# A transformer block with ternary weights: weights loaded transposed, group sums on TensorE, maxima split by reductions

**Profile.** One profiled execution on the slowest core, in us unless ns is written; L12 is line 12 of the kernel. 1 busy time (PEld: TensorE's weight loads), 2 busy tenths in 40 slices (PEclk: granted clock), 3 DMA queues, 4 the chain that ended last, 5 costly groups with the idle time before them and its releaser, 6 DMA issues.

```text
span 171.9 us, 4581 instructions
## 1 busy us (share of the span) xinstructions
PE 157.8 (92%) x1987; PEld 133.7 (78%) x1988; DVE 124.7 (73%) x209; ACT 111.9 (65%) x169; POOL 81.0 (47%) x90
## 2 busy tenths in 40 slices
PE   7969999977979999999997799999999999999991
PEld 2548688855847768889986589898778899989991
DVE  1161999998999899999989994176526567573653
ACT  3228999998666746881886417677995553863740
POOL 5235069149932664004059650730488513777521
PEclk9999999999999999999999699999999999999998
DMA  4999920330000000000000000000010001000101
GB/s 142 379 349 385 380 100 4 91 160 0 6 4 0 4 0 4 0 0 4 0 0 4 2 4 0 0 4 0 4 65 0 4 2 61 0 0 4 61 0 61
DMA packets 7115, 9.82 MB, mean 57 GB/s; under 512 B 820, under 2 KB 5812, under 8 KB 6968
## 3 DMA queue, kind: packets, MB, share of 16 engines
q1 hardware_dynamic: 6392, 9.18, 15.4%
q10 hardware_dynamic: 704, 0.36, 0.7%
HBM read 8.49 MB, written 1.06 MB: 56 GB/s over the span
## 4 chain that ended last, share of the span: by engine, by line
PE 68%; ACT 15%; DVE 11%; issue 4%; DVEq 0%
PE PS L1437 17%; PE PS L1446 7%; PE PS L1336 5%; PE PS L1277 5%; ACT probs L523 4%; PE PS L1427 4%; PE PS L1407 4%; DVE nparts L888 4%; PE PS L1344 4%; PE PS L1381 4%; PE PS L1320 3%; PE PS L1354 3%; ACT wsign L559 2%; PE PS L1456 2%; DVE nsplit L897 1%
## 5 line engine op out<-in xcount | busy, mean ns | idle before, releaser
L1437 PE MATMUL PS<-h2p,wguT 128*128 128x256 f32 x256 | 33.3, 286 | 0.2
L1437 PEld LDWEIGHTS PS<-h2p,wguT 128*128 128x128 f32 x256 | 31.4, 191 | 1.0 <-issue 0.5
L888 DVE TENSOR_REDUCE nparts<-PS 128x6 f32<-128x768 f32 x32 | 29.1, 951 | 3.1 <-PE PS L1362 3.1
L523 ACT ACTIVATE probs<-PS 128x768 f32<-128x768 f32 x32 | 24.2, 817 | 6.2 <-PE PS L1390 4.2
L539 ACT ACTIVATE sg<-PS 128x512 f32<-128x512 f32 x16 | 9.5, 594 | 14.4 <-PE PS L1437 14.4
L303 POOL TENSOR_SCALAR_AFFINE_SELECT probs<-probs 128x1024 f32<-128x1024 f32 x12 | 13.3, 1105 | 11.7 <-ACT probs L523 11.7
L324 POOL TENSOR_TENSOR hsq<-hsq 128x512 f32<-128x512 f32 x11 | 15.2, 1380 | 3.0 <-ACT hsq L549 3.0
L930 DVE TENSOR_TENSOR hb<-sg,PS 128x512 f32<-128x512 f32 x16 | 10.9, 685 | 7.4 <-ACT sg L539 7.1
L1336 PE MATMUL PS<-hT,wqk 128*128 128x256 f32 x64 | 15.1, 383 | 0.2 <-ACT hT L492 0.2
L1381 PE MATMUL PS<-q,k 32*128 32x256 f32 x128 | 11.4, 424 | 3.0 <-DVE nparts L888 1.3
L544 ACT ACTIVATE hp<-hb 128x512 fp32r<-128x512 f32 x16 | 10.1, 640 | 6.2 <-DVE hb L930 6.2
(11 more groups left out here) (121 smaller groups left out, 346.9 us busy)
## 6 DMA issues: line engine op xcount, KB each, us to landing
wraw<-in_w_gate_up SPq DMA_DIRECT2D x2, 1024.0 KB, 10.3
xs<-in_x SPq DMA_DIRECT2D x4, 256.0 KB, 6.6
wmod_sb<-in_wmod SPq DMA_DIRECT2D x1, 1024.0 KB, 11.2
wraw<-in_w_down SPq DMA_DIRECT2D x1, 1024.0 KB, 14.2
gate<-gates SPq DMA_DIRECT2D x1, 1024.0 KB, 4.7
out_x<-ob SPq DMA_DIRECT2D x8, 128.0 KB, 1.8
wmod_sb<-in_wmod SPq DMA_DIRECT2D x1, 512.0 KB, 4.2
wqk<-in_w_attn SPq DMA_DIRECT2D x1, 512.0 KB, 5.5
```

The lines of the kernel that those rows point to most:

```text
L523: return nc.scalar.activation(probs[:, u, 2 * h:2 * h + 2, :], two_banks(at)[:, :, 0:HW], ACT.Exp, scale=SCALE)
L888: return nc.vector.tensor_reduce(nparts[b % 2][:, u, 2 * h:2 * h + 2, :], two_banks(at)[:, :, 0:HW].rearrange("p a (k n) -> p a k n", n=P) ...
L1437: last = mm(bank(at + g)[:, i * T:(i + 1) * T], wguT[:, n % CT, col:col + P], h2p[:, n // CT, n % CT, :], start=(n == 0), stop=(n == 2 * C ...
```

**Starting point.**

| what | us |
|---|---|
| time, median of 3 runs (lowest, highest) | 174.09 (172.79, 174.95) |
| time of the profiled execution | 173.84 |
| its span | 171.9 |
| busy in it: TensorE, VectorE, ScalarE, GpSimd | 157.8, 124.7, 111.9, 81.0 |
| VectorE, three group sums (L962) | 6.8 |
| VectorE, three comparisons (L970) | 6.8 |
| VectorE, three products each by scale (L250) and sign (L976) | 3.6, 3.6 |
| VectorE, three subtractions (L240) and additions (L245) | 4.4, 4.0 |
| VectorE, two magnitudes (L955), five copies of turned weights (L981) | 1.4, 3.2 |
| TensorE, 48 turned weight blocks (L1494) | 4.2 |
| TensorE, 27 matmuls on zeros (L1277) | 9.7 |

**Computes.**

```python
def ternary_quant(w_fp32, g=64):
    w = w_fp32.astype(jnp.bfloat16)
    w_g = w.reshape(-1, g)
    scale = jnp.clip(jnp.mean(jnp.abs(w_g), axis=-1, keepdims=True), 1e-08, None)
    q = jnp.clip(jnp.round(w_g / scale), -1, 1)
    w_hat = (q * scale).reshape(w.shape)
    return w + jax.lax.stop_gradient(w_hat - w)
...
mod = (_silu(c) @ wmod).reshape(4, 6, 1, -1)
sa, ca, ga, sb, cb, gb = (mod[:, i] for i in range(6))
ga = (2 * (ga >= 0) - 1) * jnp.maximum(jnp.abs(ga), 0.25)     # gb the same
h = _layernorm(x) * (1 + ca) + sa
x = x + ga * attention(h)          # 16 heads, causal softmax, projections with biases
h = _layernorm(x) * (1 + cb) + sb
gate, up = jnp.split(jnp.einsum('bsd,hd->bsh', h, ternary_quant(w_gate_up)), 2, axis=-1)
hn = rms_norm(silu(gate) * up)
x = x + gb * jnp.einsum('bsh,dh->bsd', hn, ternary_quant(w_proj))
```

**Change tried.** The host hands both ternary weights over transposed, so that the input channel is on the partitions and a group of 64 is half of the partition axis. A matmul with a 128 x 128 matrix of ones in two blocks gives each element the sum of its group; the eviction multiplies it by half of 1/64, and the comparison, the product with a signed 2 and the mask all take bf16 tiles of one shape. The sum of ternary part and weight is written straight into the tiles that the matmuls read; the 48 transposes and their copies are gone. The split of the maxima uses reductions over short axes in place of copies and subtractions, and so do the last two operations of some moments. In the opening ScalarE and VectorE share the first normalization and modulation, the modulation's matmuls repeat their 4 columns 16 times with no matmuls on zeros between them, both halves of Q and K are projected before the first scores, and V after them. Some evictions move between ScalarE and VectorE (the first, sixth and eighth head eviction of eight to VectorE, three of the four y copies to ScalarE). The last two hidden tiles of the last batch are worked one by one. The order of all engines through the four batches is new.

```diff
+REPEATS = (16, 1)
+LAST_TILES = ((3, 3), (3, 4))
...
-            for q in range(QB):
+            for q in range(QB if n else 1):
                 last = nc.scalar.activation(xn[n % 2][:, q, :], src[:, q, :], ACT.Identity,
...
+        def normalized_rest():
+            return nc.vector.tensor_scalar(xn[0][:, 1, :], xs[:, 0, 1, :], rstd[:, 0, 1:2], nbias[:, 0, 1:2], ALU.mult, ALU.add)
+        def modulated_rest(at):
+            return nc.vector.tensor_scalar(hT[0][:, 1, :], bank(at + 1)[:, 0:T], modc[:, 3, 0:1], modc[:, 1, 0:1], ALU.mult,
+                                           ALU.add)
...
         def split_maxima(b):
-            parts = nparts[b % 2][:, :, :, :].rearrange("p u g k -> p (u g) k")
-            link(nc.vector.tensor_tensor(nmax[:, 1, :], parts[:, :, 0], parts[:, :, 1], ALU.min),
-                 nc.vector.tensor_copy(nmax[:, 0, :], parts[:, :, 2]))
-            link(nc.vector.tensor_copy(nsplit[:, :, 0, :], nmax[:, :, :]))
-            return nc.vector.tensor_tensor(nsplit[:, :, 1, :], nmax[:, :, :], nsplit[:, :, 0, :], ALU.subtract)
+            parts = nparts[b % 2][:, :, :, :].rearrange("p u g (q k) -> p (u g) q k", k=2)
+            link(nc.vector.tensor_reduce(by_query(nmax[:, :, :, 0]), parts, axis=AX.X, op=ALU.min),
+                 nc.vector.tensor_reduce(by_query(nsplit[:, :, 0, :]), parts, axis=AX.X, op=ALU.min))
+            link(nc.vector.tensor_reduce(nmax[:, :, :, 1], nsplit[:, :, 0, :].unsqueeze(3), axis=AX.X, op=ALU.max, negate=True))
+            return nc.vector.tensor_reduce(nsplit[:, :, 1, :], nmax[:, :, :, :], axis=AX.X, op=ALU.add)
...
-        def group_scale(i):
-            link(nc.vector.tensor_reduce(wabs[:, gs], wmask[:, cols].rearrange("p (g n) -> p g n", n=GROUP), axis=AX.X,
-                                         op=ALU.add))
-            link(nc.vector.tensor_scalar(wscale[:, gs], wabs[:, gs], 1.0 / GROUP, 1e-8, ALU.mult, ALU.max))
-            return nc.vector.tensor_scalar(wthr[:, gs], wscale[:, gs], 257.0 / 512.0, None, ALU.mult)
+        def scales_out(n, at):          # on ScalarE: activation Copy with the same scale
+            return nc.vector.tensor_scalar(half[:, n * BANK:(n + 1) * BANK], bank(at), 0.5 / GROUP, None, ALU.mult)
+        def least_scales(i):
+            return nc.vector.tensor_scalar(half[:, chunk(i)], half[:, chunk(i)], 0.5e-8, None, ALU.max)
+        def weight_signs(i):            # was on ScalarE
+            return nc.vector.tensor_scalar(wsign[:, chunk(i)].bitcast(I16), wb[:, chunk(i)].bitcast(I16), -0x8000, 0x4000,
+                                           ALU.bitwise_and, ALU.bitwise_or)
         def above_half(i):
-            mask = wmask[:, i * QW:(i + 1) * QW].rearrange("p (g n) -> p g n", n=GROUP)
-            return nc.vector.tensor_tensor(
-                mask, mask, wthr[:, i * QG:(i + 1) * QG].unsqueeze(2).to_broadcast([P, QG, GROUP]), ALU.is_gt)
+            return nc.vector.tensor_tensor(wmag[:, chunk(i)], wmag[:, chunk(i)], half[:, chunk(i)], ALU.is_gt)
+        def scaled(i):
+            return nc.vector.tensor_tensor(half[:, chunk(i)], half[:, chunk(i)], wsign[:, chunk(i)], ALU.mult)
+        def ternary(i):
+            return nc.vector.tensor_tensor(wmag[:, chunk(i)], wmag[:, chunk(i)], half[:, chunk(i)], ALU.mult)
+        def plus_weights(i):
+            dst = wguT[:, i, :] if i < CT else wdnT[:, :, :].rearrange("p t n -> p (t n)")
+            return nc.vector.tensor_tensor(dst, wmag[:, chunk(i)], wb[:, chunk(i)], ALU.add)
...
-                        if n == 0 and (j, t) != (1, CT - 1):
-                            keep_warm(2, NBANKS - 1)
...
+        def gate_up_tile(b, u, at):
+            for g in range(2):
+                col = g * HID + (u + GU - 1) * P
+                for n in range(2 * CT):
+                    last = mm(bank(at)[:, g * T:(g + 1) * T], wguT[:, n % CT, col:col + P], h2p[:, n // CT, n % CT, :],
+                              start=(n == 0), stop=(n == 2 * CT - 1))
...
-        def turn_weights(n, at):
+        def group_sums(n, at):
+            return mm(bank(at), same_group, wmag[:, n * BANK:(n + 1) * BANK], start=True, stop=True)
...
-            keep_warm(13, NBANKS - 1)
+            keep_warm(10, NBANKS - 1)
...
-            keep_warm(3, 0)
             pe.wait_ge(wqk_in, 16)
+            pe.wait_ge(modulated_rest_done, 1)
             project_qk(0, 0, 0).then_inc(project_qk_done, 1)
-            pe.wait_ge(wv_in, 16)
-            project_v(0, 1).then_inc(project_v_done, 1)
-            pe.wait_ge(heads_out_done, 1)
+            project_qk(0, 1, 1).then_inc(project_qk_done, 1)
+            pe.wait_ge(heads_out_dve, 1)
             pe.wait_ge(const_in_, 16)
             scores_by_query(0, 0, 2, 4).then_inc(scores_by_query_done, 1)
+            pe.wait_ge(wv_in, 16)
+            project_v(0, 0).then_inc(project_v_done, 1)
...
-            keep_warm(3, 4)
             scores_by_query(1, 1, 4, 6).then_inc(scores_by_query_done, 1)
-            keep_warm(3, 0)
...
 # VectorE, between the first batch's maxima and the second's
+            least_scales(0).then_inc(least_scales_done, 1)
+            least_scales(1).then_inc(least_scales_done, 1)
+            above_half(0).then_inc(above_half_done, 1)
+            above_half(1).then_inc(above_half_done, 1)
+            scaled(0).then_inc(scaled_done, 1)
+            weight_signs(1).then_inc(weight_signs_done, 1)
+            ternary(0).then_inc(ternary_done, 1)
+            scaled(1).then_inc(scaled_done, 1)
+            less_weights(0).then_inc(less_weights_done, 1)
+            weight_signs(2).then_inc(weight_signs_done, 1)
+            plus_weights(0).then_inc(plus_weights_done, 1)
             dve.wait_ge(scores_by_query_done, 5)
+            maxima(1, 0, 0, 2).then_inc(maxima_done, 1)
```

More of the change, by code:

```diff
@@ L35, in adaln_block @@
     QB = T // P
-    HID = w_down.shape[1]
+    HID = w_down.shape[0]
     HT = HID // P
-    GT = 2 * HT
     SCALE = float(D) ** -0.5
@@ L93, in adaln_block @@
         vz = [sb(f"vz{i}", [P, QB, H, ROWS]) for i in range(2)]
-        nparts = [sb(f"nparts{i}", [P, NQUAD, 4, 3]) for i in range(2)]
-        nmax = sb("nmax", [P, QB, H])
+        nparts = [sb(f"nparts{i}", [P, NQUAD, 4, 4]) for i in range(2)]
+        nmax = sb("nmax", [P, QB, H, 2])
         nsplit = sb("nsplit", [P, QB, 2, H], BF16)
@@ L156, in adaln_block @@
[L156 to L160, removed]
@@ L228, in _, with tiles, chunk @@
             sp.wait_ge(out_sent, 16 * QB * B)
+        def tiles(b, u):
+            return slice(u + GU - 1, u + GU) if (b, u) in LAST_TILES else slice(2 * u, 2 * u + 2)
         def hidden_low(ops, b, u):
-            hs = slice(2 * u, 2 * u + 2)
+            hs = tiles(b, u)
             return ops.tensor_tensor(hp[:, 1, hs, :], hb[:, hs, :], hp[:, 0, hs, :].bitcast(F32), ALU.subtract)
[L237 to L250, removed]
+        def chunk(i):
+            return slice(i * QW, (i + 1) * QW)
         def values_place(b, at):
@@ L489, in modulated1 @@
             def modulated1(b, at):
-                for t in range(CT):
+                for t in range(CT if b else 1):
                     last = nc.scalar.activation(hT[b % 2][:, t, :], bank(at)[:, t * T:(t + 1) * T], ACT.Identity,
@@ L736, in _ @@
             silus(1, 3, 4).then_inc(silus_done, 1)
+            act.wait_ge(scores_by_key_done, 9)
+            exps(2, 0, 0, 0).then_inc(exps_done, 1)
+            exps(2, 0, 1, 2).then_inc(exps_done, 1)
+            act.wait_ge(hidden_done, 8)
+            act.wait_ge(square_sums_done, 1)
+            squares(1, 3).then_inc(squares_act, 1)
+            act.wait_ge(scores_by_key_done, 10)
+            exps(2, 1, 0, 0).then_inc(exps_done, 1)
+            exps(2, 1, 1, 4).then_inc(exps_done, 1)
@@ L832, in moments @@
                 if n in FULL_MOMENTS:
-                    link(*[nc.vector.bn_aggr(stat[:, n, q, :], bnst[:, n, q, :]) for q in range(QB)])
-                    nc.vector.tensor_scalar(vareps[:, n, :], stat[:, n, :, 1], LN_EPS, None, ALU.add)
-                    return nc.vector.tensor_scalar(nmean[:, n, :], stat[:, n, :, 0], -1.0, None, ALU.mult)
+                    link(*[nc.vector.bn_aggr(stat[:, n, q, 0:2], bnst[:, n, q, :]) for q in range(QB)])
+                    nc.vector.tensor_reduce(vareps[:, n, :], stat[:, n, :, 1:3], axis=AX.X, op=ALU.add)
+                    return nc.vector.tensor_reduce(nmean[:, n, :], stat[:, n, :, 0:1], axis=AX.X, op=ALU.max, negate=True)
                 for q in range(QB):
-                    last = nc.vector.bn_aggr(stat[:, n, q, :], bnst[:, n, q, :])
+                    last = nc.vector.bn_aggr(stat[:, n, q, 0:2], bnst[:, n, q, :])
                 return last
@@ L983, in _ @@
             nc.vector.memset(warm[:, :], 0.0).then_inc(warm_ready, 1)
+            nc.vector.memset(stat[:, :, :, 2], LN_EPS).then_inc(spare_ready, 1)
+            for i in range(2):
+                nc.vector.memset(nparts[i][:, :, :, 3], -MASKED).then_inc(spare_ready, 1)
```

(234 more changed lines are left out.)

1059 lines of the change are left out of this document (436 added, 623 removed).

**Estimate beforehand.** VectorE was taken to set the pace from 18 to 48 and 66 to 96 us, TensorE hardly pausing from 96 us on; 174.1 - 5.5 (that stretch) - 2 (opening) - 0.5 (last tile) = 166.0 us, range 160.5 to 171.0.

**Effect.** The kernel now needs 4.2% less time.

| kernel | median us | ratio to the kernel before (95% interval) |
|---|---|---|
| before, in the same comparison | 174.52 | 1 |
| after | 167.42 (165.87 to 169.32) | 0.958 (0.947 to 0.969) |

The change takes 7.1 us off. The profiled executions show 6.5 of them, 171.9 against 165.4 us of span (167.13 us of time after).

A forecast was written before the change was run, and what follows sets the result against it.

The forecast's parts named there:

- The main cause: From 18 to 48 and 66 to 96 us VectorE sets the pace and TensorE waits; the stretch shrinks by about 5.5 us.
- the moved evictions: VectorE takes over three head evictions (about 1.6 us each) and one modulation (1.1), hands over copies worth 2.5: plus 3 us.
- The split: Split of the maxima: its cast took 0.70 us in the mean, 1.20 on the chain; four splits may save 5 us.
- VectorE's work on the ternary weights: About 35.8 us before, about 32 after, by cheaper comparisons and group sums moved to TensorE: a saving of 3.6 us.
- The opening: Before the first scores: three warming matmuls dropped, first normalization, modulation and an eviction shared, V later: about 2 us shorter.
- The end: The finer last tile, at the end of the kernel, gives perhaps 0.5 us.
- The way to the other side: VectorE block of some 11 us before the second batch's maxima starves TensorE, clock falls: 176 us; chance of slower 0.08.

**Why the prediction was right, and where it failed.**

I forecast 166.0 us, 160.5 to 171.0, and faster; 167.42 were measured, against 174.52 for the kernel before.

**The main cause: VectorE sets the pace in the first 96 us, gets some 5.5 us less to do, and the kernel is shorter by as much.** Right in the main, and near in size partly by luck. The main cause of the measured gain is that VectorE has less to do where TensorE waits for it. Given the new split of the maxima alone, the kernel before went from 174.47 to 171.28 us; with a packed comparison as well, one of two bf16 tiles of the same shape, it took 169.79. Those two are 4.7 of the 7.1 us. Put back into a version of the changed kernel whose opening is steady (163.28 us), the old split cost 3.4 us (166.66), and a comparison as slow as the old one at least 3.3 (two executions at 166.43 and 166.81, eight above 171).

Two errors in the size cancel. From the first scores to the third batch's first gate and up projection VectorE's busy time fell by 9.1 us, well over 5.5: the moved evictions cost less there than the 3 us forecast, as one of the three head evictions stands in the opening, and four products of 128 x 512 took 0.69 us instead of 1.10. But the stretch is only 5.9 us shorter, as VectorE did not set the pace everywhere. From 22 to 39 us the chain of the kernel before runs over ScalarE, and with the packed comparison the stretch from 26.3 to 39.8 us took 13.5 us as before, though VectorE had 2.1 us less to do in it. ScalarE's busy time in the middle of the kernel fell by 16.0 us (90.79 to 74.80) with the change. The other 2.4 us of the gain were not taken apart: ScalarE's relief, TensorE's lost transposes and zeros, the group sums, the moved evictions and the new order share them.

**The split: four times about 1.3 us of VectorE time, 5 us.** The size was right (8.8 to 3.7 us), and 3.2 us of it reached the end in the kernel before. The prediction knew no reason for the slow operations. The traces have it: copies, casts and subtractions of 16 or 32 elements take 0.16 to 0.19 us when GpSimd is idle and 1.13 to 1.30 when it works on two tensors, and end when GpSimd's operation does; the reductions take 0.19 to 0.29 in either case. The Trainium skill's page "SBUF — State Buffer", section "Who interferes with whom", says that VectorE and GpSimd share a pair of ports that one of them holds for a whole instruction, that copies, casts and operations with two SBUF inputs can need it, and that a reduction on this chip never does; these rows agree. One does not: beside a GpSimd operation on a single tensor of 4 partitions, early in the changed kernel with the old split, the subtraction kept its 0.19 us, though it has two SBUF inputs.

**VectorE's work on the ternary weights: about 35.8 us before, about 32 after.** The prices were right, the first sum was not: the rows of the table add to 33.8 us, or 34.9 with the small scale operations (1.1). The groups after add to 31.7, so 3.2 us were saved and not 3.6. The comparison of two bf16 tiles took 1.22 us, as the product of the same shape did, and the sum that writes fp32r 2.28. The Trainium skill's page "VectorE: DVE Perf Modes", section "The perf-mode tier table", has 1224 ns for an operation on two bf16 tensors of 2048 elements and 2293 for fp32; the 1218 and the 2283 ns of the old comparison, whose threshold was float32, agree.

**The opening: 2 us shorter.** This step failed. The first scores begin at 16.15 us, as before at 16.12. The shorter path is there, but TensorE ran it at the lower clock: 0.50 from 9 to 15 us, and 6.29 us for two projections that take 3.69 at the full clock. Five matmuls on zeros, put where TensorE waits anyway, keep the clock at 1.00, bring the first scores to 13.65 us and the kernel to 163.28 us, 4.1 below the change as it stands. The prediction named the dropped zeros as a way to a lower clock, but only behind the long VectorE block, and took the 2 us without it.

**The end: 0.5 us from working the last hidden tiles one by one.** 0.6 was measured, but over the whole stretch from the third batch's first gate and up projection on. The tiles alone were not tried, so it is not shown that they did it.

**The way to the other side: a block of some 11 us of VectorE work starves TensorE, and its clock falls.** The block came, from about 32 to 44 us, but TensorE was busy for all 12.00 us of it, as the scores by key, projections of Q, K and V and the first weighted values stand beside it. The margin is small. With the slow comparison put back, VectorE was busy without a break from 33 to 48 us in a traced execution of 172.60 us; TensorE stood still from 46 to 49 us, and its clock was 0.50 from 49 to 53.

**What to carry to other kernels.**

Which engine sets the pace is read stretch by stretch from the chain: from 26 to 39 us VectorE was nearly as busy as ScalarE, and taking 2.1 us of work off VectorE gained nothing there. Small operations on a critical chain are best priced one by one, with what the other engines do at that moment: a mean of 0.70 us hid 0.18 and 1.20. Where VectorE and GpSimd work side by side, a reduction over a short axis can stand in for a copy, a cast or a subtraction. And before matmuls on zeros are dropped from an opening, look at the granted clock of the projections behind it: here five of them in existing gaps were worth more than half of the whole change.

**What the runs showed that I had not expected.**

- GpSimd can lose as well: one gate product of 128 x 512 took 5.88 us after, beside a run of VectorE operations on the ternary weights that kept their 0.69, 1.22 and 2.28 us. It ended 1.1 us after the last of them. Before, the four gate products took 1.29 us in the mean.

```profile
38.95 5.88 POOL L296 TENSOR_TENSOR wg<-wpr,gate 128x512 f32<-128x512 f32 x1 [6.70 <-DMA gate<-gates]
```

- The opening's clock can change though nothing on TensorE did. With only the split exchanged in the kernel before, the granted clock was 0.50 from 12 to 15 us, where it had been 1.00. The changed kernel's executions spread over 165.87 to 169.32 us, with the gaps of its opening filled over 162.96 to 163.56; that the opening's clock makes this spread is not shown.
- A shift of a few us decides whether the old split is slow: 0.18 us for its cast at 56.26 in one kernel, 1.13 at 50.84 in another of the same order.
